# Attention visits of even length, and a period of its own for every load

### What is the reference?

```python
x = L0_attn_X                                   # (2, 8192, 1024) f32
xn = _layernorm(x, axis=-1)
q, k, v = xn @ Wq, xn @ Wk, xn @ Wv
scores = where(causal, -inf, q @ k.T)
s = softmax(scores / sqrt(1024)) @ v
h = silu(xn @ (w_gate/127).T) * (xn @ (w_up/127).T)
g = silu(h @ (w_down/127).T)
return x + s * g
```

### Which lines change?

Tiles 8 and 9 visit superblocks 1 and 2 in the early visits, no longer in the later ones, so that these visits are of 4, 3, 5, 3, 3 periods where they were of 3, 2, 5, 4, 4; the units are the same 72. The periods of the query sums follow. The computed spreads of the key and value loads are replaced by written tables, as are the places of query, weight and residual loads; in `key_parts`, (v, first, per_unit) puts piece m of visit v behind unit first + int(m / per_unit). Tiles 10 and 11 are projected three periods after their diagonal where it was four. The residuals of the last two tiles have other addresses, and their loads are earlier, with a wait on the last product of visit 8.

```diff
--- before.py
+++ after.py
@@ -198,8 +198,8 @@
     return (x - 16) // 3, 1 + (x - 16) % 3
 
 
-VISITS = [(0, [1, 0] + list(range(2, 8))), (1, list(range(2, 8))), (2, list(range(4, 8))),
-          (3, list(range(6, 16))), (2, list(range(8, 16))), (1, list(range(8, 16))),
+VISITS = [(0, [1, 0] + list(range(2, 8))), (1, list(range(2, 10))), (2, list(range(4, 10))),
+          (3, list(range(6, 16))), (2, list(range(10, 16))), (1, list(range(10, 16))),
           (0, list(range(8, 16))), (4, list(range(8, 16))), (5, list(range(10, 16))),
           (6, list(range(12, 16))), (7, [15, 14])]
 UNITS = [(v, sb, t) for v, (sb, tiles) in enumerate(VISITS) for t in tiles]
@@ -225,7 +225,7 @@
 KIND = [kind_of(i) for i in range(NPAIR)]
 RANK = {i: r for r, i in enumerate(i for i in range(NPAIR) if KIND[i] == "s")}
 SUMMED = sorted({UNITS[2 * i][2] // 2 for i in RANK})
-SUM_PERIOD = {2: 1, 3: 1, 4: 6, 5: 8, 6: 10, 7: 11}
+SUM_PERIOD = {2: 1, 3: 1, 4: 5, 5: 9, 6: 12, 7: 13}
 FIRST_RANK = {v: min(RANK[i] for i in RANK if UNITS[2 * i][0] == v)
               for v in range(len(VISITS)) if any(UNITS[2 * i][0] == v for i in RANK)}
 KEY_SUM_VISITS = sorted(FIRST_RANK)
@@ -242,7 +242,7 @@
 for _i in DIAGONALS[:-1]:
     for _k in range(2):
         TAKE[2 * _i + 3 + _k] = UNITS[2 * _i + _k][2]
-    PROJ[_i + {0: 5, 4: 4, 30: 4}.get(_i, 3)] = [UNITS[2 * _i + _k][2] for _k in range(2)]
+    PROJ[_i + {0: 5, 4: 4}.get(_i, 3)] = [UNITS[2 * _i + _k][2] for _k in range(2)]
 
 LOADED = [v for v in range(len(VISITS)) if v != 4]
 
@@ -262,30 +262,40 @@
     return sum(1 for w in LOADED if w <= v and w % 2 == v % 2)
 
 
-def parts_by_unit(keys):
-    parts = {}
-
-    def spread(v, first, room):
-        for m in range(8):
-            at = first + m * room // 8
-            if not keys and at < NU - 3:
-                at += at % 2
-            parts.setdefault(at, []).append((v, m // 4, m % 4))
-
-    spread(1, 0 if keys else 2, 4)
-    for v in LOADED[2:]:
-        before = LAST_UNIT[v - 2]
-        if keys and v == 10:
-            spread(v, 62, 6)
-        elif keys:
-            spread(v, before, min(FIRST_UNIT[v] - before - 1, 5))
-        else:
-            spread(v, before + 4, min(FIRST_UNIT[v] - before - 1, 6) if v < 10 else 2)
-    return parts
-
-
-KEY_PARTS = parts_by_unit(True)
-VALUE_PARTS = parts_by_unit(False)
+def parts(v):
+    return [(v, m // 4, m % 4) for m in range(8)]
+
+
+def key_parts():
+
+    by_unit = {}
+    for v, first, per_unit in ((1, 0, 1), (2, 8, 1.5), (3, 16, 1.5), (5, 32, 2), (6, 38, 2),
+                               (7, 44, 1), (8, 52, 1), (9, 60, 1.5), (10, 62, 1.5)):
+        for m, one in enumerate(parts(v)):
+            by_unit.setdefault(first + int(m / per_unit), []).append(one)
+    return by_unit
+
+
+def value_parts():
+
+    by_period = {}
+    for v, split in ((1, {2: 2, 3: 3, 4: 3}), (2, {6: 0, 7: 3, 8: 5}), (3, {10: 4, 11: 4}),
+                     (5, {18: 4, 19: 4}), (6, {21: 4, 22: 4}), (7, {24: 3, 25: 3, 26: 2}),
+                     (8, {28: 3, 29: 3, 30: 2}), (9, {32: 4, 33: 4}), (10, {35: 8})):
+        left = parts(v)
+        for i, count in split.items():
+            by_period.setdefault(i, []).extend(left[:count])
+            left = left[count:]
+        assert not left
+    return by_period
+
+
+KEY_PARTS = key_parts()
+VALUE_PARTS = value_parts()
+QUERIES_AT = {0: (4, 5, 6, 7), 5: (8, 9, 10, 11), 9: (12, 13), 12: (14, 15)}
+WEIGHTS_AT = {1: range(0, 5), 2: range(5, 8)}
+RESIDUALS_AT = {3: (0,), 4: (1,), 6: (2,), 7: (3,), 10: (4,), 11: (5,), 13: (6, 7),
+                27: (8,), 28: (9,), 31: (10,), 32: (11,), 33: (14,), 34: (12, 15)}
 
 
 def attention_order():
@@ -362,7 +372,7 @@
             for k, at in enumerate(where):
                 slots.setdefault(at, []).append(("kt", v, k))
         else:
-            for k, at in enumerate(((i - 1, "between"), (i - 1, "end"), (i - 1, "last"),
+            for k, at in enumerate(((i - 1, "middle"), (i - 1, "end"), (i - 1, "last"),
                                     (i, "between"))):
                 slots.setdefault(at, []).append(("kt", v, k))
     for p in SUMMED:
@@ -461,8 +471,8 @@
     yT = at("yT", [128, 2, DC, 128], BF16, R + 8192)
     gres = at("gres", [128, 2, DM], BF16, R + 12288)
     xres = at("xres", [128, 2, DM], F32, R + 16384)
-    gres2 = at("gres2", [128, 2, DM], BF16, 81920)
-    xres2 = at("xres2", [128, 2, DM], F32, 106496)
+    gres2 = at("gres2", [128, 2, DM], BF16, 90112)
+    xres2 = at("xres2", [128, 2, DM], F32, 81920)
 
     ps = nc.alloc_psum_tensor("ps", [128, 6 * 512], F32)
     pst = nc.alloc_psum_tensor("pst", [128, 2 * 512], F32)
@@ -1263,6 +1273,8 @@
                 place = f - 12 if f >= 14 else f % 2
                 if 2 <= f < 14:
                     a.wait_ge(s_ad, f - 1)
+                if f == 14:
+                    a.wait_ge(s_st, 7 * RANK[LAST_UNIT[8] // 2 - 1] + 7)
                 a.dma_start(out=xr, in_=xq_h[t]).then_inc(s_rl[place], 16)
                 a.dma_start(out=gr, in_=g_s[t]).then_inc(s_rl[place], 16)
 
@@ -1436,39 +1448,27 @@
             for jj in range(4):
                 load_values(0, 1, jj)
             a.activation(out=al[:, 0:1], in_=half[:, 0:1], func=AF.Exp).then_inc(s_one, 1)
-            for n in range(NU):
-                i = n // 2
-                if KIND[i] == "s" and n == 2 * i:
+            for i in range(NPAIR):
+                if KIND[i] == "s":
                     copy_products(i)
-                exponentials(n)
-                if n == 0:
-                    for own in range(4, 8):
-                        load_query(own)
-                if n % 2 == 0:
-                    for t in range(8, 16):
-                        if n == (OF_TILE[t - 8][-1] // 2 + 1) * 2:
-                            load_query(t)
-                if n in (2, 4, 6, 8):
-                    for c in range(n - 2, n):
-                        load_weights(c)
-                if n == 6:
+                exponentials(2 * i)
+                for t in QUERIES_AT.get(i, ()):
+                    load_query(t)
+                for c in WEIGHTS_AT.get(i, ()):
+                    load_weights(c)
+                for v, k, jj in VALUE_PARTS.get(i, ()):
+                    load_values(v, k, jj)
+                if i == NPAIR - 1:
+                    load_residual(13)
+                if i == 3:
                     for k in range(2):
                         a.wait_ge(s_gs[k], 16 * NT // 2)
-                    load_residual(0)
-                    load_residual(1)
-                if n % 2 == 0 and i - 1 in PROJ:
+                for f in RESIDUALS_AT.get(i, ()):
+                    load_residual(f)
+                if i - 1 in PROJ:
                     for t in PROJ[i - 1]:
                         store_out(PLACE[t])
-                done = i - 1 if i == NPAIR - 1 else i - 2
-                if n % 2 == 0 and done in PROJ:
-                    for t in PROJ[done]:
-                        if PLACE[t] + 2 < 14:
-                            load_residual(PLACE[t] + 2)
-                if n == NU - 1:
-                    load_residual(14)
-                    load_residual(15)
-                for v, k, jj in VALUE_PARTS.get(n, ()):
-                    load_values(v, k, jj)
+                exponentials(2 * i + 1)
             store_out(12)
             empty_result(FIN[14])
             store_out(13)

```

### What does the profiler show before the change?

How to read it: one execution, slowest core, us unless ns; L and a number is a source line. 1 busy time by engine, 2 the same in 40 slices (tenths; PEclk the granted TensorE clock), 3 DMA queues, 4 the chain that set the end, 5 groups by cost and what they waited for, 6 DMA issues and landing times.

```text
span 1155.7 us, 16459 instructions; the slowest of 8 cores (1140.4 to 1155.7 us)
## 1 busy us (share of the span) xinstructions
PE 1085.6 (94%) x5008; PEld 488.2 (42%) x5008; DVE 707.7 (61%) x1048; ACT 282.4 (24%) x502; POOL 87.9 (8%) x162
## 2 busy tenths in 40 slices
PE   4899999999999999989998699979999999999896
PEld 2444444444444444434443244334444444444342
DVE  5676665557774214676654477756767666666563
ACT  3512321123333110011122122112333333323210
POOL 2320112111111001011100000000000000000000
PEclk9999999999999999999999899989999999999898
DMA  8969964487542946666469959975667676758995
GB/s 269 265 138 174 214 164 136 137 190 193 119 101 48 163 73 133 140 157 153 118 185 196 212 92 230 184 142 137 142 123 134 123 131 115 142 119 168 183 194 163
DMA packets 223891, 179.11 MB, mean 155 GB/s; under 512 B 180928, under 2 KB 180928, under 8 KB 222144
## 3 DMA queue, kind: packets, MB, share of 16 engines
q1 hardware_dynamic: 197600, 106.76, 42.9%
q10 hardware_dynamic: 22032, 48.24, 15.5%
q0 software_dynamic: 4176, 23.07, 13.2%
HBM read 124.03 MB, written 35.65 MB: 138 GB/s over the span
## 4 chain that ended last, share of the span: by engine, by line
PE 79%; SPq 7%; DMA 6%; DVE 4%; issue 2%; ACT 1%; ACTq 0%; DVEq 0%
PE ps L1738 12%; PE ps L1793 9%; PE ps L1515 8%; PE ps L1522 8%; PE pst L1793 6%; PE ps L1638 6%; PE ps L1576 6%; SPq L665 4%; PE ps L1619 4%; PE ps L1548 4%; PE pst L1832 3%; PE ps L1730 2%; DMA pT<-pb 2%; SPq L733 2%; PE pst L1515 2%; PE pst L1522 2%
## 5 line engine op out<-in xcount | busy, mean ns | idle before, releaser
L1793 PE MATMUL ps<-xbuf,pT 128*128 128x512 bf16 x616 | 156.2, 394 | 16.6 <-DMA pT<-pb 16.6
L1793 PE MATMUL pst<-xbuf,pT 128*128 128x512 bf16 x472 | 111.7, 383 | 6.0 <-DMA pT<-pb 6.0
L1515 PE MATMUL ps<-xnq,wgu_b 128*128 128x512 bf16 x440 | 105.6, 383 | 4.4 <-ACT xnq L1355 4.4
L1061 DVE TENSOR_TENSOR ps<-ps,cq 128x512 f32<-128x512 f32 x81 | 56.7, 700 | 80.1 <-ACT cq L1410 77.2
L1522 PE MATMUL ps<-xnq,wgu_b 128*128 128x512 bf16 x440 | 104.4, 380 | 0.0
L1793 PEld LDWEIGHTS ps<-xbuf,pT 128*128 128x128 bf16 x616 | 61.9, 101 | 96.1 <-issue 28.8
L1425 ACT ACTIVATE pb<-ps,nm 128x1024 bf16<-128x1024 f32 (+1 forms) x72 | 75.8, 1053 | 68.0 <-DVE nm L1048 53.4
L1045 DVE TENSOR_REDUCE mx<-ps 128x1 f32<-128x1024 f32 (+1 forms) x72 | 83.9, 1165 | 13.4 <-PE ps L1738 7.8
L1738 PE MATMUL ps<-ksum,qsum 128*128 128x512 bf16 x324 | 83.1, 379 | 0.0
L1031 DVE TENSOR_TENSOR hact<-silu,ps 128x512 bf16<-128x512 bf16 x55 | 37.7, 686 | 74.0 <-PE ps L1522 72.3
L1410 ACT ACTIVATE cq<-ps 128x512 f32<-128x512 f32 x81 | 48.3, 597 | 103.6 <-PE ps L1738 103.6
(11 more groups left out here) (160 smaller groups left out, 1431.3 us busy)
## 6 DMA issues: line engine op xcount, KB each, us to landing
xst<-xo SPq DMA_DIRECT2D x48, 512.0 KB, 5.1
xbuf<-xn_s ACTq DMA_DIRECT2D x80, 256.0 KB, 6.2
xn_s<-xnr SPq DMA_DIRECT2D x48, 256.0 KB, 5.3
wgu_b<-wgu POOLq DMA_DIRECT2D x20, 512.0 KB, 11.0
xst<-xq SPq DMA_DIRECT2D x16, 512.0 KB, 15.1
xres<-xq ACTq DMA_DIRECT2D x16, 512.0 KB, 7.4
out<-oacc ACTq DMA_DIRECT2D x15, 512.0 KB, 3.8
wd_b<-wd POOLq DMA_DIRECT2D x3, 2048.0 KB, 32.2
```

The lines of the kernel that those rows point to most:

```text
L1061: v.tensor_tensor(score_bank(dst), score_bank(src), cq[:, copy, :], ALU.add).then_inc(s_add, 1)
L1515: ins = t.matmul(bank(pair, 0), wgu[:, hb % WG, 0, c, :], xnq[:, 4 * qb:4 * qb + 4, c, :], start=(c == 0), stop=(c == DC - 1))
L1793: ins = t.matmul(dst[:, hf * 512:(hf + 1) * 512], pT[n % NPT][:, jj, :], xbuf[v % 2][block][:, jj % 4, hf * 512:(hf + 1) * 512], start=(jj ...
```

### How fast was the old version?

| | before |
|---|---|
| time, median of 2 runs | 1157.54 us (1152.57 and 1162.51) |
| the profiled execution | 1157.33 us, span 1155.7 us (core 5) |
| spans of the 8 cores | 1140.4 to 1155.7 us, granted clock 0.982 to 0.990 |
| PE busy over the span | 1085.6 us (94%) |
| VectorE / ScalarE busy | 707.7 / 282.4 us |
| one maximum (`mx`, 128x1024), VectorE | 1.17 us, 72 of them |
| one exponential (`pb`, 128x1024), ScalarE | 1.05 us, 72 of them |
| one product of 128x512 on PE | about 0.38 us, its weight load (0.10 us) overlaps |
| one full period of attention when PE never waits | 12.95 us (chain of waits, 871.01 to 883.96 us) |

### What was expected?

The prediction took PE as the limit in attention wherever loads keep up. Gains of 21 us in crowded stretches less 9 us for late keys gave net 12 us, so 1146 us, range 1127 to 1163.

### Did it help?

New time over old: 1.0169, so slower.

The change makes the kernel slower: 1176.43 us median against 1156.52 us of the kernel before, run beside it, a ratio of 1.0169 with a 95% interval of 1.0132 to 1.0207. The profiled execution took 1173.38 us, with spans of 1157.0 to 1171.7 us and granted clocks of 0.977 to 0.986 where they were 0.982 to 0.990.

What follows compares the result with a forecast made beforehand.

Steps and rivals of the forecast that it cites:

- The first step: In attention, PE is the limit wherever the loads keep up, and a full period then takes 12.95 us.
- The gain: Crowded stretches of attention at 640 to 660, 760 to 800 and 1040 to 1080 us: 21 us won back in all.
- the stretch at 760 to 800 us: Expected to be whole again: 7.1 us of waiting and 5 us of clock won back.
- The stretch at 1040 to 1080 us: Half of its 5.4 us of idle and 3.6 us of clock expected back, 4.5 us.
- the price of the late keys: Openings of visits 1, 7 and 8: last key piece lands late for VectorE's key sum, 3 us each, 9 us lost.
- Its strongest rival: Late keys and queries hold VectorE 6 to 8 us each, clock drops, crowded stretches only move: 1183 us; slower had 0.04.
- Its other half: The rival's queries: four (8 to 11) loaded in the period that sums two of them, holding VectorE 6 to 8 us each.

### Why was the prediction wrong?

It said 1146 us, 12 us faster than the 1157.5 us known then, in a range up to 1163 us; measured was 1176.4 against 1156.5 us, 20 us (1.7%) slower. The main cause of the slowdown is the new table of key loads, which puts the last of a visit's eight key pieces close to where the visit opens (a visit is a run of units that share one superblock's keys and values). With the key loads alone put back into the changed kernel it took 1152.7 us, a ratio to before of 0.9996 (0.9974 to 1.0018), and VectorE's waits for keys fell with it from 42 to 54 us on a core to 8 to 21 us. The rest of the change was left in there and is two things that cancel: a gain, and the moved loads of the end, which cost about as much.

- The first step, that TensorE (PE) is the limit wherever the loads keep up, held. Between openings PE is still busy 40.0 of 40 us at a clock of 1.00 (800 to 840 us), and what the rows place of the loss is in waits and in the clock behind them.
- The gain, put at 21 us, was the right kind and about twice too large. The 7.1 us wait for a residual's gate vanished, and the waits for transposed exponentials before 700 us fell from 11.5 to 4.9 us by core average. But the stretch at 760 to 800 us, of which 12 us were expected, did not become whole: a wait of 6.6 us for visit 3's keys took the gate's place, and the clock there was 0.83 after 0.87. The stretch at 1040 to 1080 us, counted as half won, got worse. Even with the key loads and the loads of the end put back the remaining change gave 11 us (ratio 0.9905, 0.9866 to 0.9945): PE's waits fell by 7.0 us at 700 to 800 us and by 5.2 us before that, and rose by 3.0 us at 1000 to 1110 us.
- The step that failed is the price of the late keys: three visits, 1, 7 and 8, at 3 us each, 9 us, and nothing for the others. The measured price is about 20 us (1.7% between the ratios 1.0169 and 0.9996; the two medians are 23.8 us apart). The mechanism was named rightly, a last piece that leaves only behind the last units' exponentials while the first key sum needs all eight. So was the price of visits 1 and 7: by core average PE waited 3.0 us for keys at visit 1 and 3.2 us for exponentials behind VectorE at visit 7; at visit 8 it hardly waited (VectorE 0.2 us on the slowest core). What was put at nothing are visits 3 and 9, whose last pieces are issued two units ahead of the opening: PE waited 5.1 and 7.4 us for keys there (before: 0.7 and 0 us), up to 10.4 us on one core. In both, the unit that carries the last pieces also carries the transpose of a projected tile's result, which on the slowest core held SyncE's queue for 5.7 and 8.7 us. The prediction took 4.7 us for a landing, the median, and nothing for the queue ahead; just ahead of visit 9's last pieces three transposes took 12.2 to 16.1 us to land.
- The clock behind each new wait was left out: eight products take 3.42 us after the 10.4 us wait where they take 1.89 us. Over all cores the mean granted clock fell from 0.986 to 0.981, about 5 us by my estimate.
- A second term was missing: the loads of the end. The prediction looked at no row of the last 45 us. There two waits, 8.9 and 5.4 us, are what the change made of 4.4 and 1.4 us. Putting back the values of the last two visits, the residuals of the last six tiles and the projection of tiles 10 and 11, besides the keys, brought another 10 us (1143.2 us). The exponentials of unit 68, for one, took 4.6 us to land before, 13.1 us after, and 4.4 us with these loads put back. The same loads also fall on visit 9's last key pieces: the transposes of unit 64 just ahead of them took 5.0 and 4.9 us to land before, 11.3 and 8.2 us after, and 4.3 and 3.9 us with the loads put back. In the kernel before, whose loads are not moved, late keys cost PE 3.3 us around visit 9 instead of 7.4 us. So part of what visit 9 costs is not the key table by itself but the two tables together.
- Its strongest rival, late keys that hold VectorE 6 to 8 us each with the clock dropping behind, 1183 us, was the nearest to what happened, within 7 us, and had 4% (for 2% slower or more). Its three visits were again 1, 7 and 8, where VectorE waited 9.7, 5.3 and 0.5 us by core average, so that its total came out near for other places than it named. Its other half, the queries loaded in the period that sums them, did not show: no wait of VectorE for queries is in the trace.
- The new visits alone, in the kernel before with its old loads, measured 1.0040 (1.0004 to 1.0075), a cost of about 5 us (0 to 9 us).

What is open: how much of the end's 10 us is values, residuals or projection; which of the remaining tables, together with the visits, makes the gain of 11 us; and how far the late keys of the last two visits count by themselves (0 to 8 us, since their removal brings waits for exponentials instead). The diff also has the first key sum of visits 4 to 6 one step earlier in VectorE's program, which no run tried alone; VectorE's waits at the openings of visits 5 and 6 are 0.1 and 1.1 us by core average in the kernel after, and none with the key loads put back.

### What carries over to other kernels?

When loads are spread evenly to relieve a queue, count for the last piece not the median landing alone but everything the same queue issues ahead of it, in program order: here 5.7 and 8.7 us for one result transpose on top of 4.8 us. Look for landings in the stretch in question, not in the whole trace: the median went from 4.7 to 4.8 us while single transposes took 16 to 21 us. Check what other engines load at that moment; a table moved for one stream (values, residuals) can make another's (keys) late. And where several streams share one in-order queue, look for each wait's successor: the wait for a gate that ended at 767 us was followed by a key wait of nearly the same length (7.1 and 6.6 us), and the key wait around visit 9, with its keys early, by one for exponentials.

### What did the runs show of the hardware?

The issue of one transposing DMA of 128 rows by SyncE held its queue for 1.17 to 1.22 us at the least. From 800 to 840 us, with a DMA share of 0.48, six such issues took 1.42 us in the median. Key pieces took 1.47 us in the median over all of attention and up to 7.6 us, and one result transpose 8.68 us where the DMA share was above 1.2 (1060 to 1078 us). Landings stretch alike: 4.2 us in the median of those six, 12.2 to 16.1 us for the three transposes issued from 1061.9 to 1068.9 us.

This goes with transfers that ScalarE issues: with the values and residuals of the end and one projection put back in their old places, the exponentials of unit 68 landed after 4.4 instead of 13.3 us and those of unit 64 after 4.3 instead of 12.5 us, averages over the cores. The Trainium skill says that DMAs started by different engines "will ultimately run on the same 16 DMA engines and interleave with each other" (DMA: Bandwidth & Descriptors, Issuing engines are not separate DMA queues); these rows agree. The same section calls the time to initiate a DMA "usually small relative to the DMA itself". For these transposes it is not, 1.47 us of issue against 4.8 us to landing in the median and 8.68 of 12.2 us for the slowest issue of the slowest core, and the measurement decides here.
